# Residual and norm of the first attention spread over five head steps, and the second block's image loop written out

## The chip, the cores and the metric

One core of one Trainium2 chip runs the kernel. TensorE multiplies, VectorE, ScalarE and GpSimd do the elementwise work, SyncE issues transfers. The metric is device time of one execution in microseconds; a profiled execution also has a span, from its first to its last instruction.

## The reference

Sixteen images of 256 tokens and 512 columns pass five layers: a token mixer, then four residual layers, each followed by a layer norm. Cut to what matters here:

```python
def _layernorm(x, axis=-1, eps=1e-05):
    m = jnp.mean(x, axis=axis, keepdims=True)
    v = jnp.var(x, axis=axis, keepdims=True)
    return (x - m) / jnp.sqrt(v + eps)
...
    h = _L0_tok_ref(x, L0_tok_log_dt, L0_tok_log_w_real, L0_tok_w_imag, 512)
    h = _layernorm(h + _L0_attn_ref(h, L0_attn_w_q, L0_attn_w_k, L0_attn_w_v, L0_attn_w_o), axis=-1)
    h = _layernorm(h + _L0_ffn_ref(h, L0_ffn_weight, L0_ffn_bias), axis=-1)
    h = _layernorm(h + _L1_attn_ref(h, L1_attn_Wq, L1_attn_bq, L1_attn_Wk, L1_attn_bk, L1_attn_Wv, L1_attn_bv, L1_attn_Wo), axis=-1)
    h = _layernorm(h + _L1_ffn_ref(h, L1_ffn_rms_weight, L1_ffn_router_w, L1_ffn_w_gate, L1_ffn_w_up, L1_ffn_w_down, L1_ffn_sw_gate, L1_ffn_sw_up, L1_ffn_sw_down), axis=-1)
```

The first attention (`_L0_attn_ref`) has 16 heads of 128 columns and 4 key heads; its scores, softmax and products are causal over 256 keys. The second block is the quantised layer (`_L0_ffn_ref`) and the second attention (`_L1_attn_ref`, 16 heads of 32 columns) with both their norms. The mixture of experts (`_L1_ffn_ref`) comes last.

## The kernel before

The program runs its stages one after the other: token mixer, first attention, second block, experts, and the combination of the experts' outputs. Each stage is written engine by engine: a function per engine lists its instructions in order, and semaphores hold them against each other. There is no scheduler; what stands behind a waiting instruction on its engine waits too.

**First attention** (`attention0_loop`). `all_images` calls `step(im, s, after, before)` for 18 head steps of each image; image 0 and image 15 are written out, the 14 between them are one hardware loop (`eng.Fori`). A step holds pieces of several heads: TensorE makes the scores of head s (`sc`), the products of probabilities and values of head s-2 (`oTp`), the query projection of head s+3, the transposed probabilities of head s-1 (`pTp`), and the output projection of head s-2, which is summed over all heads in the four-byte accumulators `acc` in PSUM. Each product of float32 numbers is three products of a high and a low half (`mm3`). VectorE takes the maxima of head s (L965, result `mx`), turns the query (L895, L896), makes the low half `oTl` of head s-2 (L974), finishes the query (L899), divides the probabilities (L981, L984) and makes the low half `pTl` of the transposed ones (L990). ScalarE makes the high halves and exponentials, GpSimd adds and splits the queries.

The residual and the norm of an image are done while the next image runs, when `before` is given: at s = 1 TensorE adds the last head's output to `acc`, and VectorE runs `variance`: the residual add of `acc` into `res` (L939, twice), statistics (L942, twice), aggregation (L946, twice), and epsilon (L948). `Chain` makes each of these wait for the one before. GpSimd raises the variance to the power -0.5 at the end of its step 1 (`power`, L875), and VectorE normalises at the end of step 2 (L953, twice). SyncE then stores `res` and loads the residual of the next image into it. TensorE's first output product of an image (h = 0, in step 2) overwrites `acc`, and waits for `ln_var`, which epsilon gives.

**Second block** (`block01`). An image is a segment of 16 steps (`run_segment`); the table `PLAN` and the lags set what stands in each step. Two front segments, a loop of 7 turns over two segments each, and two back segments follow each other (`all_segments`). A segment begins, on VectorE, with the quantisation: the maximum of each row of `x1` (L1494, a TENSOR_REDUCE into `b_am`). In step 8 VectorE adds the output of the attention to the residual (L1616, `b_y`). In the loop the image's number is a register, and so are the counts that semaphores are compared with.

Of the kernel before, what the change touches and what calls it, by code (L numbers as in the profile page):

```python
# [14 lines left out]
B, S, D = 16, 256, 512  # L15
# [524 lines left out]
def attention0_loop(nc, m, wq, wk, wv, wo, rope_in, mask_in, ident_in, h0, h1):  # L540
# [40 lines left out]
    mx_ready = m.sem("mx_ready")  # L581
# [5 lines left out]
    pt_lo = m.sem("pt_lo")  # L587
    pv_ready = m.sem("pv_ready")
    ot_hi = m.sem("ot_hi")
    ot_lo = m.sem("ot_lo")  # L590
    o_done = m.sem("o_done")
    ln_chain = m.sem("ln_chain")
    ln_var = m.sem("ln_var")
    ln_rstd = m.sem("ln_rstd")
# [1 line left out]
    stored = m.sem("stored")  # L596

    head = lambda h: 0 <= h < NH
    LN_STEPS = 3
    PAIRED = NKV + 2  # L600
    products = lambda r: turn[r % 2 if r < PAIRED else 0]
    block = m.ctx.enter_context(nc.Block())
# [40 lines left out]
    def _(pe):  # L643
# [40 lines left out]
        def output(im, h):  # L684
            pe.wait_ge(ot_lo, im.n + (h + 2))
            if h == 0:
                pe.wait_ge(ln_var, im.i + 1)
            for t in range(ST):
                mm = mm3(pe, acc[t][:, :], [x[:, t * P:(t + 1) * P] for x in oT], [x[:, h, :] for x in wo],
                         h == 0, h == NH - 1)  # L690
            mm.then_inc(o_done, 1)
# [130 lines left out]
    @block.gpsimd  # L822
    def _(pool):
        pool.sem_inc(rope_lo, 2)
        pool.memset(nhalf[:, :], -0.5)

        def parts(r):
            return (kT[0][:, r, :], kT[1][:, r, :]) if r < NKV else (q[r % 2][0][:, :], q[r % 2][1][:, :])

        def add(im, r):  # L830
            u = K_UNIT[r] if r < NKV else Q_UNIT[r - NKV]
            a, b = products(r)
            pool.wait_ge(proj_used, im.u + (3 + u + 1))
            pool.tensor_tensor(a, a, b, ALU.add).then_inc(rope_sum, 1)  # L834

        def rest_of(im, r):
            hi, lo = parts(r)
            pool.wait_ge(rope_hi, im.r + (r + 1))
            pool.tensor_tensor(lo, products(r)[0], hi.bitcast(F32), ALU.subtract).then_inc(rope_lo, 1)  # L839

        def start(im):
            add(im, 0)
            add(im, 1)
            rest_of(im, 0)
            rest_of(im, 1)
            rest(im)

        def rest(im):
            add(im, 2)
            add(im, 3)  # L850
            rest_of(im, 2)
            add(im, NKV)
            rest_of(im, 3)
            rest_of(im, NKV)
            add(im, NKV + 1)

        def step(im, s, after, before):
            if s == 0:
                rest_of(im, NKV + 1)
            if head(s + 2):  # L860
                add(im, NKV + s + 2)
                rest_of(im, NKV + s + 2)
            if s == 1 and before:
                power(before)
            if after and s == NH:
                add(after, 0)
                add(after, 1)
                rest_of(after, 0)
                rest_of(after, 1)
            elif after and s == NH + 1:  # L870
                rest(after)

        def power(im):
            pool.wait_ge(ln_var, im.i + 2)
            pool.tensor_tensor(mv[:, :, 1], mv[:, :, 1], nhalf[:, :], ALU.pow).then_inc(ln_rstd, 1)  # L875

        all_images(pool, start, step, power)

    @block.vector
    def _(dve):  # L880
        dve.sem_inc(proj_used, 3)
        for first in (mx_ready, ot_lo, pt_lo, ln_var):
            dve.sem_inc(first, 1)
        dve.wait_ge(consts, 64)

# [44 lines left out]
            v_split(im, 1)  # L930
            queries(im, 1)

        def variance(im):

            ch = Chain(dve, ln_chain, im.i * LN_STEPS)
            dve.wait_ge(o_done, im.n + (NH + 1))
            dve.wait_ge(res_landed, im.i * (16 * ST) + 16 * ST)
            for t in range(ST):
                ins = dve.tensor_tensor(res[:, t, :], res[:, t, :], acc[t][:, :], ALU.add)  # L939
            ch(ins)  # L940
            for t in range(ST):
                ins = dve.bn_stats(st[:, t, :], res[:, t, :])  # L942
            ch(ins)
            carry_wait(dve, dve_passed)
            for t in range(ST):
                ins = dve.bn_aggr(mv[:, t, :], st[:, t, :])  # L946
            ch(ins)
            dve.tensor_scalar(mv[:, :, 1], mv[:, :, 1], LN_EPS, None, ALU.add).then_inc(ln_var, 1)  # L948

        def normalise(im):  # L950
# [6 lines left out]
        def step(im, s, after, before):  # L957
            n = im.n
            if head(s):
                h = s  # L960
# [10 lines left out]
            if head(s - 2):  # L971
                h = s - 2
# [5 lines left out]
            if head(s):  # L978
                h = s
# [7 lines left out]
            if head(s - 1):  # L987
                h = s - 1
                dve.wait_ge(pt_hi, n + (h + 1))
                dve.tensor_tensor(pT[1][:, :], pTp[:, 0:3 * P], pT[0][:, :].bitcast(F32), ALU.subtract)\  # L990
                   .then_inc(pt_lo, 1)
            if s == 1 and before:
                variance(before)
            if s == 2 and before:
                normalise(before)
            if after and s in (NH - 2, NH - 1):
                x_split(after, s - (NH - 2))
# [4 lines left out]
                rest(after)  # L1002

        def finish(im):
            variance(im)
            normalise(im)

# [94 lines left out]
def all_segments(eng, plan, h):  # L1102
    run_segment(Segment(-1, "front", 1), plan, h)
    run_segment(Segment(0, "front", 0), plan, h)
    with eng.Fori(0, (B - 2) // 2) as i:
        run_segment(Segment(i * 2 + 1, "all", 1), plan, h)
        run_segment(Segment(i * 2 + 2, "all", 0), plan, h)
    run_segment(Segment(B - 1, "back", 1), plan, h)
    run_segment(Segment(B, "back", 0), plan, h)

# [1364 lines left out]
```

## Time and profile before

| what | value |
|---|---|
| median of 3 runs | 3661.39 us (3650.56 to 3669.72) |
| the profiled execution | 3656.74 us |
| its span | 3654.9 us |
| TensorE, matmuls | 3000.4 us busy (82%) |
| TensorE, weight loads | 2602.3 us (71%) |
| VectorE | 2592.2 us (71%) |
| ScalarE | 1574.5 us (43%) |
| GpSimd | 960.2 us (26%) |
| mean granted TensorE clock | 0.932 of full |

Busy is the time in which an engine works on an instruction of the program; the shares are of the whole span. Weight loads run beside matmuls. A granted clock of 1.00 is 2.4 GHz, 0.50 is 1.2 GHz. Durations below come from the one profiled execution. A row of windows gives the stretch, its length, then busy time and number of instructions of TensorE, weight loads, VectorE, ScalarE and GpSimd, the granted clock, and share and rate of the transfers.

### The profile page before, as it was taken

The numbers are of one execution on the slowest core, as the hardware profiler recorded it, in microseconds if no ns is written. First come the engines' busy times: TensorE is split into PE (matmuls) and PEld (weight loads), VectorE is DVE, ScalarE is ACT, GpSimd is POOL, SyncE is SP. The second block draws the span as 40 slices with busy tenths as digits, with TensorE's granted clock in tenths as the row PEclk, the third lists the DMA queues.
The fourth block names the chain that finished last, engine by engine and source line by source line (L and its number), as shares of the span: only waits on it lengthen the run. The fifth ranks groups of instructions, "written<-read, shape, count | busy, mean of one in ns | idle before, by whom it ended". The sixth has DMA issues, their size and how long they took to land. (4 is left out here: it accounts for less than half of the span.)

```text
span 3654.9 us, 60625 instructions
## 1 busy us (share of the span) xinstructions
PE 3000.4 (82%) x18910; PEld 2602.3 (71%) x18926; DVE 2592.2 (71%) x6815; ACT 1574.5 (43%) x4548; POOL 960.2 (26%) x1195
## 2 busy tenths in 40 slices
PE   4768999999999999999679888888965788898830
PEld 4767888888888888888657777777743677777720
DVE  9976777777777777777657777777745556666635
ACT  5533343443443443444345555555543234444412
POOL 0003333333333333333222122222210712222235
PEclk9999999999999999999879989899977999999965
DMA  2220000000000000000100000000021014554535
GB/s 85 75 98 21 18 18 17 17 17 17 17 17 17 17 17 17 9 15 13 56 12 24 12 24 23 12 23 23 17 82 46 18 41 156 176 176 164 161 125 185
DMA packets 121354, 190.34 MB, mean 52 GB/s; under 512 B 74865, under 2 KB 77554, under 8 KB 115090
## 3 DMA queue, kind: packets, MB, share of 16 engines
q1 hardware_dynamic: 106642, 147.96, 12.2%
q0 software_dynamic: 14592, 41.04, 4.1%
q8 instruction: 43, 0.70, 0.1%
q14 instruction: 77, 0.63, 0.1%
HBM read 131.22 MB, written 57.75 MB: 52 GB/s over the span
## 5 line engine op out<-in xcount | busy, mean ns | idle before, releaser
L834 POOL TENSOR_TENSOR turn<-turn 128x256 f32<-128x256 f32 x272 | 200.7, 738 | 791.4 <-DVE turn L899 791.4
L430 PE MATMUL proj<-xTh,wqh 128*128 128x256 f32 x1024 | 298.9, 292 | 0.0
L431 PE MATMUL proj<-xTl,wqh 128*128 128x256 f32 x1024 | 289.6, 283 | 0.0
L432 PE MATMUL proj<-xTh,wql 128*128 128x256 f32 x1024 | 289.5, 283 | 0.0
L430 PE MATMUL acc<-woh,oTh 128*128 128x512 f32 x512 | 228.4, 446 | 65.9 <-DVE oTl L974 61.9
L965 DVE CUSTOM_DVE_ANT_0 prob<-sc,mask 128x128 f32<-128x128 f32 (+1 forms) x512 | 162.7, 355 | 152.6 <-PE sc L432 151.0
L984 DVE TENSOR_SCALAR prob<-prob,inv 128x128 f32<-128x128 f32 (+1 forms) x512 | 253.7, 535 | 9.1
L796 ACT ACTIVATE oTh<-oTp 128x256 fp32r<-128x256 f32 x256 | 98.4, 384 | 366.3 <-PE oTp L432 366.3
L1410 ACT ACTIVATE b_prob<-b_prob,b_mx 128x128 f32<-128x128 f32 (+1 forms) x512 | 227.0, 447 | 50.9 <-DVE b_mx L1588 50.1
L801 ACT ACTIVATE prob<-prob,mx 128x128 f32<-128x128 f32 (+1 forms) x512 | 226.6, 446 | 50.9 <-DVE mx L965 50.8
L839 POOL TENSOR_TENSOR ql<-turn,qh 128x256 fp32r<-128x256 f32 x240 | 177.1, 738 | 135.0 <-ACT qh L772 135.0
L1339 PE MATMUL b_oTp<-b_pTh,b_vh 128*128 128x256 f32 (+1 forms) x512 | 164.7, 322 | 55.5 <-DVE b_pTl L1595 54.9
L420 PE MATMUL kps<-vv,s 128*128 128x64 f32 x512 | 136.2, 422 | 87.8 <-DVE s L296 46.4
L432 PE MATMUL acc<-woh,oTl 128*128 128x512 f32 x512 | 205.8, 402 | 0.0
L431 PE MATMUL acc<-wol,oTh 128*128 128x512 f32 x512 | 204.6, 400 | 0.0
L431 PEld LDWEIGHTS proj<-xTl,wqh 128*128 128x128 f32 x1024 | 196.3, 192 | 0.6
L430 PEld LDWEIGHTS proj<-xTh,wqh 128*128 128x128 f32 x1024 | 196.1, 191 | 0.6
L432 PEld LDWEIGHTS proj<-xTh,wql 128*128 128x128 f32 x1024 | 195.6, 191 | 0.0
L430 PE MATMUL e_gu<-e_xTh,e_wh 128*128 128x512 f32 x496 | 193.1, 389 | 1.5 <-DVE e_xTl L2199 1.5
L431 PE MATMUL e_gu<-e_xTl,e_wh 128*128 128x512 f32 x496 | 193.0, 389 | 0.0
L432 PE MATMUL e_gu<-e_xTh,e_wl 128*128 128x512 f32 x496 | 193.0, 389 | 0.0
L420 PEld LDWEIGHTS kps<-vv,s 128*128 128x128 f32 x512 | 123.9, 332 | 89.8 <-issue 89.8
(375 smaller groups left out, 10060.3 us busy)
## 6 DMA issues: line engine op xcount, KB each, us to landing
e_wraw<-in_wexp SPq DMA_DIRECT2D x24, 1536.0 KB, 6.6
ys<-e_yb SPq DMA_DIRECT2D x23, 1024.0 KB, 5.4
h<-kout SPq DMA_DIRECT2D x16, 512.0 KB, 3.9
xs<-h SPq DMA_DIRECT2D x32, 256.0 KB, 3.0
res<-h SPq DMA_DIRECT2D x32, 256.0 KB, 3.7
h<-res SPq DMA_DIRECT2D x16, 512.0 KB, 2.8
b_x<-h SPq DMA_DIRECT2D x16, 512.0 KB, 4.0
h<-b_y SPq DMA_DIRECT2D x16, 512.0 KB, 3.0
```

Of the source, the lines that this page charges most:

```text
L420: mm = pe.matmul(kps[chunk % 4][:, h, :], s1[chunk % S_BUFS][:, h], vv[n % 2][:, j * HC + h, :], start=True, stop=one)
L430: pe.matmul(out, lhs[0], rhs[0], start=start, stop=False)
L431: pe.matmul(out, lhs[0], rhs[1], start=False, stop=False)
L432: return pe.matmul(out, lhs[1], rhs[0], start=False, stop=stop)
L796: act.activation(oT[0][:, :], oTp[:, 0:S], ACT.Copy).then_inc(ot_hi, 1)
L801: ins = act.activation(prob[h % 2][:, a:b], prob[h % 2][:, a:b], ACT.Exp, bias=mx[:, h % 2, t:t + 1], scale=-1.0, accum_out=sums[:, h % 2, ...
L834: pool.tensor_tensor(a, a, b, ALU.add).then_inc(rope_sum, 1)
L839: pool.tensor_tensor(lo, products(r)[0], hi.bitcast(F32), ALU.subtract).then_inc(rope_lo, 1)
L965: ins = dve.tensor_tensor_reduce(out=prob[h % 2][:, a:b], in0=sc[:, a:b], in1=mask[:, 2 * P - (b - a):2 * P], scale=-SCALE, scalar=BIG, op ...
L984: ins = dve.tensor_scalar(prob[h % 2][:, a:b], prob[h % 2][:, a:b], inv[:, h % 2, t:t + 1], None, ALU.mult)
L1339: mm = pe.matmul(o[:, first:S], v[seg.parity][a][:, t, cols], p[b][:, keys], start=r == 0 and t == 0 and n == 0, stop=r == 3 and t == 1 an ...
L1410: ins = act.activation(prob[s % 4][:, a:b], prob[s % 4][:, a:b], ACT.Exp, bias=mx[:, s % 4, t:t + 1], scale=-1.0, accum_out=sums[:, seg.pa ...
```

## The change

In the first attention `variance` is cut in three. The residual add stays at s = 1 and gives a new semaphore, `acc_read`, for which TensorE's first output product now waits. The statistics stand at the end of step 3, aggregation and epsilon at the end of step 4, GpSimd's power in step 5, and the normalisation at the end of step 6. `finish`, behind the last image, runs all of it in a row. In the second block the loop over 7 turns becomes a Python loop, so 14 segments are written out with the image's number as a constant.

```diff
     head = lambda h: 0 <= h < NH
-    LN_STEPS = 3
+    LN_STEPS = 2
...
             if h == 0:
-                pe.wait_ge(ln_var, im.i + 1)
+                pe.wait_ge(acc_read, im.i + 1)
...
-            if s == 1 and before:
+            if s == 5 and before:
                 power(before)
...
-        for first in (mx_ready, ot_lo, pt_lo, ln_var):
+        for first in (mx_ready, ot_lo, pt_lo, ln_var, acc_read):
             dve.sem_inc(first, 1)
...
-        def variance(im):
-
-            ch = Chain(dve, ln_chain, im.i * LN_STEPS)
+        def residual(im):
             dve.wait_ge(o_done, im.n + (NH + 1))
             dve.wait_ge(res_landed, im.i * (16 * ST) + 16 * ST)
             for t in range(ST):
                 ins = dve.tensor_tensor(res[:, t, :], res[:, t, :], acc[t][:, :], ALU.add)
-            ch(ins)
+            ins.then_inc(acc_read, 1)
+
+        def statistics(im):
+            dve.wait_ge(acc_read, im.i + 2)
             for t in range(ST):
                 ins = dve.bn_stats(st[:, t, :], res[:, t, :])
-            ch(ins)
+            ins.then_inc(ln_chain, 1)
+
+        def variance(im):
+            dve.wait_ge(ln_chain, im.i * LN_STEPS + 1)
             carry_wait(dve, dve_passed)
             for t in range(ST):
                 ins = dve.bn_aggr(mv[:, t, :], st[:, t, :])
-            ch(ins)
+            ins.then_inc(ln_chain, 1)
+            dve.wait_ge(ln_chain, im.i * LN_STEPS + 2)
             dve.tensor_scalar(mv[:, :, 1], mv[:, :, 1], LN_EPS, None, ALU.add).then_inc(ln_var, 1)
...
             if s == 1 and before:
+                residual(before)
+            if s == 3 and before:
+                statistics(before)
+            if s == 4 and before:
                 variance(before)
-            if s == 2 and before:
+            if s == 6 and before:
                 normalise(before)
...
         def finish(im):
+            residual(im)
+            statistics(im)
             variance(im)
             normalise(im)
...
-    with eng.Fori(0, (B - 2) // 2) as i:
-        run_segment(Segment(i * 2 + 1, "all", 1), plan, h)
-        run_segment(Segment(i * 2 + 2, "all", 0), plan, h)
+    for b in range(1, B - 1):
+        run_segment(Segment(b, "all", b % 2), plan, h)
```

VectorE in the first attention's loop, from the end of head step 1 into step 2, before (in brackets the semaphores that an instruction waits for; an ISA row on `sc` is a part of the maxima):

```order
L990 TENSOR_TENSOR pTl<-pTp,pTh 128x384 [waits pt_hi]
L939 TENSOR_TENSOR res<-res,acc 128x512 [waits res_landed,o_done]
L939 TENSOR_TENSOR res<-res,acc 128x512
L942 BN_STATS st<-res 128x6 [waits ln_chain]
L942 BN_STATS st<-res 128x6
L946 BN_AGGR mv<-st 128x2 [waits ln_chain]
L946 BN_AGGR mv<-st 128x2
L948 TENSOR_SCALAR mv<-mv 128x2 [waits ln_chain]
L965 ISA prob,mx<-sc,mask 128x128 [waits sc_ready,pt_ready]
```

The same place now:

```order
L996 TENSOR_TENSOR pTl<-pTp,pTh 128x384 [waits pt_hi]
L938 TENSOR_TENSOR res<-res,acc 128x512 [waits res_landed,o_done]
L938 TENSOR_TENSOR res<-res,acc 128x512
L971 ISA prob,mx<-sc,mask 128x128 [waits sc_ready,pt_ready]
L971 ISA mx 128x1
L971 ISA prob,mx<-sc,mask 128x256
```

Five instructions have left the place between the residual add and the maxima of head 2. VectorE from the end of step 3 into step 4, now (before, the maxima stood right behind `pTl`):

```order
L990 TENSOR_SCALAR prob<-prob,inv 128x256
L996 TENSOR_TENSOR pTl<-pTp,pTh 128x384 [waits pt_hi]
L944 BN_STATS st<-res 128x6 [waits acc_read]
L944 BN_STATS st<-res 128x6
L971 ISA prob,mx<-sc,mask 128x128 [waits sc_ready,pt_ready]
```

The two statistics have come here, ahead of the maxima of head 4. VectorE in the second block, at the end of the loop's body, before (the first two rows are the last work of a body, the next two its end; the row maximum L1494 then stands first in the body):

```order
L1588 ISA b_mx 128x1
L1595 TENSOR_TENSOR b_pTl<-b_pTp,b_pTh 128x384 [waits b_pt_hi]
L1105 REGISTER_ALU
L1105 COMPARE_AND_BRANCH
L1588 ISA b_prob,b_mx<-b_sc,b_mask 128x128 [waits b_sc_ready,b_pt_ready]
```

The end of the second segment and the start of the third, now:

```order
L1599 ISA b_mx 128x1
L1606 TENSOR_TENSOR b_pTl<-b_pTp,b_pTh 128x384 [waits b_pt_hi]
L1505 TENSOR_REDUCE b_am<-b_x 128x2 [waits b_x1_landed]
L1506 TENSOR_SCALAR b_am<-b_am 128x2 [waits b_fq_chain]
L1507 RECIPROCAL b_rs<-b_am 128x2 [waits b_fq_chain]
```

The register arithmetic and the branch are gone; the row maximum follows `b_pTl` directly. (Rows of the order carry the line numbers of their own kernel.)

## Rows read from the trace of the kernel before

**Rows 1.** Windows, first attention: two images, low stretch (busy us by engine; granted clock).

```profile
846.75:941.54 94.79, 88.80 (x610) 81.21 (x609) 72.75 (x218) 38.00 (x120) 30.02 (x41) 0.98 0.07 17
941.54:1035.26 93.72, 87.42 (x610) 79.72 (x609) 72.57 (x219) 38.24 (x120) 30.02 (x41) 1.00 0.07 17
885.31:888.72 3.41, 3.41 (x17) 3.21 (x16) 3.01 (x10) 0.52 (x2) 0.73 (x1) 0.50 0.12 44
```

**Rows 2.** VectorE's timeline, short image, steps 1 to 4: start, us, instruction.

```profile
973.55 1.27 DVE L939 TENSOR_TENSOR res<-res,acc 128x512 f32<-128x512 f32 x2
...
974.86 1.28 DVE L942 BATCH_NORM_STATS2 st<-res 128x6 f32<-128x512 f32 x2
...
976.85 0.29 DVE L965 CUSTOM_DVE_ANT_0 prob<-sc,mask 128x128 f32<-128x128 f32 x1
...
978.40 0.42 DVE L974 TENSOR_TENSOR oTl<-oTp,oTh 128x256 fp32r<-128x256 f32 x1
...
980.70 1.35 DVE L953 TENSOR_SCALAR res<-res,mv 128x512 f32<-128x512 f32 x2
...
981.97 0.28 DVE L965 CUSTOM_DVE_ANT_0 prob<-sc,mask 128x128 f32<-128x128 f32 x1
...
986.55 0.29 DVE L965 CUSTOM_DVE_ANT_0 prob<-sc,mask 128x128 f32<-128x128 f32 x1 [0.65 <-PE sc L432]
```

**Rows 3.** TensorE's timeline, same image (in brackets: idle before, releaser).

```profile
973.69 0.39 PE L430 MATMUL oTp<-pTh,vh 128*128 128x256 f32 x1 [1.04 <-DVE pTl L990]
...
978.95 0.49 PE L430 MATMUL acc<-woh,oTh 128*128 128x512 f32 x1 [2.55 <-DVE oTl L974]
...
980.44 0.22 PE L430 MATMUL sc<-kTh,qh 128*128 128x128 f32 x1
...
983.99 0.50 PE L430 MATMUL acc<-woh,oTh 128*128 128x512 f32 x1 [0.24 <-DVE oTl L974]
...
985.48 0.22 PE L430 MATMUL sc<-kTh,qh 128*128 128x128 f32 x1
```

**Rows 4.** Windows of the second block, cut at the first add into b_y.

```profile
1932.79:1986.33 53.54, 48.96 (x341) 40.85 (x344) 39.77 (x136) 30.24 (x101) 12.01 (x11) 0.87 0.07 21
1986.33:2040.20 53.87, 46.37 (x341) 38.21 (x344) 39.73 (x136) 30.13 (x101) 12.01 (x11) 0.94 0.06 20
2040.20:2089.78 49.58, 43.83 (x341) 35.56 (x342) 39.48 (x135) 29.91 (x101) 12.04 (x11) 1.00 0.06 21
2089.78:2146.50 56.72, 49.95 (x341) 41.54 (x343) 39.81 (x135) 30.24 (x101) 12.02 (x11) 0.85 0.06 19
2146.50:2196.82 50.32, 44.98 (x341) 37.03 (x342) 39.51 (x135) 30.04 (x101) 12.02 (x11) 0.97 0.06 21
2196.82:2252.92 56.10, 48.92 (x341) 40.95 (x343) 39.90 (x136) 30.25 (x101) 12.01 (x11) 0.88 0.06 19
2252.92:2304.85 51.93, 46.41 (x341) 37.83 (x343) 39.60 (x135) 30.14 (x101) 12.03 (x11) 0.93 0.07 21
```

**Rows 5.** VectorE's timeline, the row maximum: inside a body, then behind a turn.

```profile
2066.57 1.21 DVE L1494 TENSOR_REDUCE b_am<-b_x 128x2 f32<-128x1024 f32 x1
...
2118.86 1.22 DVE L1494 TENSOR_REDUCE b_am<-b_x 128x2 f32<-128x1024 f32 x1 [2.63 <-issue]
```

**Rows 6.** VectorE's waits, second block: total us, times, longest.

```profile
DVE b_am L1494 <- issue: 15.6, 6, 2.6
...
DVE b_prob L1588 <- issue: 0.2, 1, 0.2
```

**Rows 7.** SyncE's timeline: the load of the row.

```profile
2104.67 0.38 SPq L1229 DMA_DIRECT2D b_x<-h  x1
```

**Rows 8.** Transfers, 1867 to 2010 us: instruction pages; time to landing.

```profile
q14 instruction: 7, 0.06, 0.1%
...
b_x<-h SPq DMA_DIRECT2D x2, 512.0 KB, 4.0
```

**Rows 9.** TensorE's timeline in the long image, the first output product.

```profile
884.14 0.49 PE L430 MATMUL acc<-woh,oTh 128*128 128x512 f32 x1 [2.54 <-DVE oTl L974]
```

More of the change, by code:

```diff
@@ L591, in attention0_loop @@
     o_done = m.sem("o_done")
+    acc_read = m.sem("acc_read")
     ln_chain = m.sem("ln_chain")
```

## The prediction

> **What bounds the kernel now.** I read the page first: the span is 3654.9 us, and no engine is busy for more than 82% of it, so the time is a sum of stages. Two stages are touched: the first attention, 16 images, and the second block, 16 images. I then cut each into one window per image, read the two instruction timelines at the places the diff names, and last the waits and the instruction fetches.
>
> In the first attention an image takes 94.79 us when TensorE's granted clock falls once in it and 93.72 us when it does not [rows 1]; of the 14 windows, 10 are of the long kind (94.79 to 95.07) and 4 of the short. Both hold a stall, which the short image shows without the clock's part. In head step 1 VectorE adds the previous image's residual, makes its statistics, aggregates them, and only then takes the maxima of head 2, at 976.85 [rows 2]. TensorE therefore stands for 2.55 us before the first output product of the image, waiting for oTl, the low half of the head's output, which VectorE could only make after those maxima [rows 3]. At the end of step 2 VectorE normalises (980.70, 1.35 us), and the maxima of head 3 come late once more, with 0.24 us of TensorE idle behind them [rows 2, 3]. In an undisturbed step VectorE has 0.65 us to spare: it waits that long for the scores (986.55) [rows 2].
>
> In the second block I cut the windows where VectorE starts the first add into b_y, in the middle of a segment. The loop runs 7 times over two segments, so it turns 6 times, and every second window holds a turn. These six are 53.87 us, then 56.72, 56.10 and again (to 0.04) 56.7, 56.1, 56.7; the seven without are 53.54, 49.58, 50.32, 51.93 and again 50.3, 51.9, 50.3 [rows 4]. Means: 56.04 and 51.13.
>
> **What a turn costs.** At the turn VectorE stands for 2.63 us with no semaphore to blame ("issue") ahead of the maximum of the next image's row; between the two segments of one body the same instruction follows without a gap [rows 5]. It happens six times, 15.6 us together, and nowhere else does VectorE wait for issue by more than 0.2 us [rows 6]. It isn't the load of the row: b_x for it was issued at 2104.67 and takes 4.0 us, so it was there some 8 us before the gap of 2116.2 to 2118.86 [rows 5, 7, 8]. So it is the loop itself, and with the loop written out it goes.
>
> A rule stands against that reading. The Trainium skill, "Advanced Engine Details and Errata", section Control Flow Timing, prices a compare-and-branch at about 108 ns and an unconditional one at about 51 ns; by it six turns would be an estimated 1 us, and writing the loop out would win next to nothing there. The trace shows 2.63 us at such a turn, and the measurement decides.
>
> **The change, part by part.** First the attention, in the short image's times [rows 2, 3].
>
> Removed from between steps 1 and 2: statistics, aggregate and epsilon. The residual add ends at 973.55 + 1.27 = 974.82. The maxima may then start at about 974.90 instead of 976.85: 1.95 us earlier. The scores they read are older than that (TensorE was by then in the products that ended in its 2.55 us idle). oTl moves from 978.40 to 976.45 and ends at 976.87; TensorE starts its output product at about 977.0 instead of 978.95, so about 0.6 us of its idle stays, and the earlier 1.04 us (waiting for pTl) stays whole. TensorE's new wait, acc_read, is given at 974.82, before oTl, so it holds nothing up.
>
> Removed from step 2: the normalisation. Scores to maxima is 1.07 us in an undisturbed step (985.48 to 986.55) and 1.53 us in step 3 (980.44 to 981.97), so 0.46 us goes.
>
> Added to the end of step 3: the statistics, 1.28 us; to step 4: aggregate and epsilon, 0.71 us at most (974.86 + 1.28 = 976.14 to 976.85); to step 6: the normalisation, 1.35 us. Each stands ahead of the next head's maxima, which oTl and then TensorE wait for. Price of 1.35 us: 0.46 us as measured in step 3 now, or 1.35 - 0.65 = 0.70 us if only the spare time hides it. I take 0.55, and for 1.28 us 0.50 (bounds 0.39 and 0.63). The 0.71 us is hidden in the 0.65 us but for 0.05. GpSimd's power moves from step 1 to step 5 and stands behind the two operations of its step, so nothing waits in its queue. The store of the image and the reload of its residual move four steps of 4.6 us (981.97 to 986.55) later; they are needed again at the next image's step 1, most of an image on, so they stay hidden; if that cover were gone, the whole transfer would stand before the residual add.
>
> Sum for one image: -1.95 - 0.46 + 0.50 + 0.05 + 0.55 = -1.31 us; 15 images have a predecessor: -19.7 us. Bounds per image: with the cheap prices -1.56, with the dear ones -1.02.
>
> The clock: the low stretch, at 1.2 instead of 2.4 GHz, begins in the long image at 885.31 [rows 1], 1.2 us behind the end of the same idle there, 2.54 us at 884.14 [rows 9]; the idle of 1.04 us [rows 3] stands ahead of it in the short image too, whose clock stays high. With at most 1.04 us and, apart from it, 0.6 us left, I take it to stay high in all: 94.79 - 93.72 = 1.07 us in 10 of 14, so about 11 of 15 images: -11.5 us. Attention together: -31 us.
>
> The second block: nothing but the six turns and the arithmetic on the loop's register goes. Six windows from 56.04 to 51.13: 6 x 4.91 = -29.5 us. About half of it is the stall itself, the rest is TensorE's clock, which falls in more of the windows with a turn (0.85 and 0.88, once 0.94, against 0.93 to 1.00, once 0.87) [rows 4]. Bounds: two windows of one clock (0.94 and 0.93) differ by 53.87 - 51.93 = 1.94 us, so without any clock gain 6 x 1.94 = -11.6 us; and if all 13 windows ran as the one of clock 1.00, 13 x 49.58 = 644.5 us stand against 694.1 us: -49.6 us.
>
> Added: code to fetch. While the second block's front and first body ran for the first time (1867 to 2010 us), queue 14 fetched 7 pages of code [rows 8], and VectorE's six issue waits all stand at turns [rows 6]. All fourteen segments will now run like that, so I price it at nothing; the cover is the work of each engine while the next page comes.
>
> Total: -31.2 - 29.5 = -60.7 us. The profiled execution took 3656.74 us, of which 1.8 us lie outside the span, so it would take about 3596 us; the median of the runs shown is 4.7 us higher than that execution, and on it the forecast is 3661.4 - 60.7 = 3600 us.
>
> **The rivals.** *The clock gains nothing.* The low stretches come back on other idle: in the second block the windows without a turn show them too, where the phase decides. Then 19.7 + 11.6 = 31 us remain: 3630 us. Against it: short and long images differ by the clock alone, and the cause of the drop shrinks by three quarters.
>
> *The stall isn't the turn's.* If VectorE paused there for something of the row maximum itself, it would pause in the written-out code too, and only the attention's 31.2 us remain: 3630 us. Against it: the same instruction has no gap in the middle of the body [rows 5]. By the rule of the Trainium skill named above ("Advanced Engine Details and Errata", Control Flow Timing) the turn is cheap too, and the time comes out much the same.
>
> *The second block runs at full clock throughout.* -31.2 - 49.6: 3581 us. For it: one window shows it; against: six of seven windows without a turn do not.
>
> *The moved pieces cost their full length.* If VectorE's spare 0.65 us were needed for what follows, steps 3, 4 and 6 would give back 1.28 + 0.71 + 1.35 = 3.34 us against 2.41 us: +0.93 us per image, +14 us, and with that idle the low clock might stay; with the second block's -29.5 the time is 3646 us, no change that can be told. Against it: the normalisation at step 2 costs 0.46 us now, not 1.35.
>
> *Slower: the written-out code starves VectorE.* Queue 14 brought 7 pages in 143 us; at that pace fourteen segments, some 714 us, take 35. If each held VectorE for the 2.63 us of a turn, that is +92 us, less 15.6 us for the turns and 31.2 us of the attention: 3706 us. It decides for slower from 47/35 = 1.3 us a page. Against it: rows 6 list no such wait in the straight passages.
>
> **How the numbers follow.** Forecast 60%, clock gains nothing 18%, full clock 9%, full length 6%, not the turn's 3%, starved 4%. The predicted time is the forecast's, 3600 us. The range goes from just under the full-clock case, 3578, to just over the two at 3630, 3632; what is left out is the full-length and the starved case and the tails of the others, about 2 in 10. A measurement of this kernel tells about 0.5% (18 us) from no change. Faster by more: the forecast, full clock and the two at 3630, 0.90; within: 0.06; slower: the starved one, 0.04.
>
> **What would show it.** In the profile of the changed kernel: first-attention images of about 92.4 us with clock 1.00; TensorE's idle before the first output product near 0.6 us; small waits of about 0.5 us for oTl in steps 4 and 7; no "issue" wait of VectorE before the row maximum; second-block windows all between 49.6 and 54 us with no alternation; several times the code pages fetched. I am wrong if the issue wait appears at other places, if the attention's windows still alternate, or if the waits in steps 4 to 7 come near the full lengths of the moved work.

## The result, and the profile after

| | before | after |
|---|---|---|
| median, same chip | 3663.84 us (3650.56 to 3669.72, 4 runs) | 3573.26 us (3570.94 to 3578.30, 4 runs) |
| span of the profiled execution | 3654.9 us | 3570.5 us |
| mean granted TensorE clock | 0.932 | 0.951 |

The ratio is 0.976, 95% interval 0.973 to 0.9789: faster, and below the range's lower end of 3578 us.

Where it came from is seen by cutting both traces at two instructions: the first row maximum of the second block, and its last add into b_y. VectorE's timeline of the kernel before, then of the changed one, shows the first cut.

```profile
1822.92 1.22 DVE L1494 TENSOR_REDUCE b_am<-b_x 128x2 f32<-128x1024 f32 x1 [0.38 <-DMA b_x<-h]
```

```profile
1785.89 1.22 DVE L1505 TENSOR_REDUCE b_am<-b_x 128x2 f32<-128x1024 f32 x1 [0.55 <-DMA b_x<-h]
```

The attention is 1822.92 - 1785.89 = 37.0 us shorter (forecast 31.2). From there to the start of the last add into b_y it was 887.0 us and is now 837.1 us: 49.9 us less (forecast 29.5). What follows takes 2.5 us more; no edit of this or of any run below touches it, and over all of them it is between 942 and 957 us. So -37.0 - 49.9 + 2.5 = -84.4 us, the difference of the spans. Both terms were too small, the second by 20 us.

**Attention.** One image of the changed kernel (windows; columns as in [rows 1]):

```profile
917.00:1009.10 92.10, 87.70 (x611) 79.81 (x609) 72.45 (x218) 38.46 (x121) 29.99 (x41) 1.00 0.07 17
```

It is 1.62 us shorter than the short image of before [rows 1], and images 1 to 14 lie within 92.03 to 92.12 us, all at clock 1.00. VectorE's timeline of the same image shows the pieces that were moved:

```profile
957.43 1.27 DVE L938 TENSOR_TENSOR res<-res,acc 128x512 f32<-128x512 f32 x2
958.62 0.28 DVE L971 CUSTOM_DVE_ANT_0 prob<-sc,mask 128x128 f32<-128x128 f32 x1
...
967.12 1.27 DVE L944 BATCH_NORM_STATS2 st<-res 128x6 f32<-128x512 f32 x2
968.31 0.27 DVE L971 CUSTOM_DVE_ANT_0 prob<-sc,mask 128x128 f32<-128x128 f32 x1
...
972.14 0.23 DVE L951 BATCH_NORM_AGGREGATE mv<-st 128x2 f32<-128x6 f32 x2
972.87 0.29 DVE L971 CUSTOM_DVE_ANT_0 prob<-sc,mask 128x128 f32<-128x128 f32 x1
```

The residual add keeps the maxima back by 958.62 - 957.43 = 1.19 us, the statistics by 968.31 - 967.12 = 1.19 us, the aggregate and epsilon by 0.73 us. The maxima begin 0.08 us before the piece ahead of them ends: instructions of VectorE overlap, and a pair costs less than its busy time of 1.27 us. TensorE's timeline, with its idle time in brackets, answers to [rows 3]:

```profile
960.71 0.49 PE L430 MATMUL acc<-woh,oTh 128*128 128x512 f32 x1 [0.43 <-DVE oTl L980]
...
970.31 0.50 PE L430 MATMUL acc<-woh,oTh 128*128 128x512 f32 x1 [0.22 <-DVE oTl L980]
...
984.60 0.50 PE L430 MATMUL acc<-woh,oTh 128*128 128x512 f32 x1 [0.32 <-DVE oTl L980]
```

Ahead of the first output product 0.43 us is left of 2.55 us; behind the statistics and the normalisation 0.22 and 0.32 us are new.

**Second block.** Windows cut as in [rows 4]: one of the ordinary kind, the one exception, and all 13 together, with the 13 of before first.

```profile
1932.79:2626.91 694.12, 614.59 (x4409) 507.93 (x4424) 515.93 (x1756) 391.90 (x1313) 156.28 (x143) 0.91 0.06 20
```

```profile
2041.71:2091.14 49.43, 43.79 (x341) 35.60 (x340) 39.42 (x135) 29.92 (x101) 12.04 (x11) 1.00 0.07 22
2289.20:2340.91 51.71, 46.33 (x343) 37.85 (x342) 39.53 (x135) 30.13 (x101) 12.04 (x11) 0.93 0.07 21
1892.98:2538.61 645.63, 572.79 (x4411) 466.40 (x4423) 512.77 (x1756) 389.38 (x1313) 156.58 (x143) 0.99 0.07 22
```

The 13 windows take 645.63 us in place of 694.12 us: 48.5 us less. There is no alternation: eleven are 49.4 to 49.7 us, one is 50.07 us, and one, at clock 0.93, is 51.71 us. The row maximum follows without a gap (VectorE's timeline; compare [rows 5]):

```profile
2117.32 0.55 DVE L1606 TENSOR_TENSOR b_pTl<-b_pTp,b_pTh 128x384 fp32r<-128x384 f32 x1
2117.79 1.21 DVE L1505 TENSOR_REDUCE b_am<-b_x 128x2 f32<-128x1024 f32 x1
```

### The profile page after: what moved, and what is told of

It reads as the page before. It is cut to its first block and busy times, and to the rows that moved or that the text cites. A ratio compares the mean times of both kernels' runs of the same rounds, so it can differ in the third digit from the quotient of the medians.

```text
span 3570.5 us, 58942 instructions
## 1 busy us (share of the span) xinstructions
PE 2948.6 (83%) x18910; PEld 2546.8 (71%) x18926; DVE 2584.9 (72%) x6815; ACT 1577.0 (44%) x4548; POOL 959.7 (27%) x1195
## 5 line engine op out<-in xcount | busy, mean ns | idle before, releaser
L1350 PE MATMUL b_oTp<-b_pTh,b_vh 128*128 128x256 f32 (+1 forms) x512 | 155.8, 304 | 43.4 <-DVE b_pTl L1606 42.8
```

The costliest lines, as they stand in the source:

```text
L1350: mm = pe.matmul(o[:, first:S], v[seg.parity][a][:, t, cols], p[b][:, keys], start=r == 0 and t == 0 and n == 0, stop=r == 3 and t == 1 an ...
```

## The experiments

All ran against the kernel before on the same chip; its medians there were 3657 to 3660 us. The changed kernel did not run beside them, so what a run adds to it or takes from it is read in the stage that was edited, and not from the two medians alone.

**One part alone.** The first run keeps the old loop of the second block and changes the attention; the second does the reverse to the kernel before.

```diff
-    for b in range(1, B - 1):
-        run_segment(Segment(b, "all", b % 2), plan, h)
+    with eng.Fori(0, (B - 2) // 2) as i:
+        run_segment(Segment(i * 2 + 1, "all", 1), plan, h)
+        run_segment(Segment(i * 2 + 2, "all", 0), plan, h)
```

> The attention's part alone: residual, statistics and norm spread over the steps as in the changed kernel, the second block's loop kept. If the two parts are independent, this takes away what the attention's images lost between the two profiles, about 37 us: some 3627 us against 3664, attention images of 92.1 us, and second-block windows that alternate as before (56 with a turn, 51 without). If the two parts work on each other, through the clock, the second block's windows change too.

> The second block written out, the attention as before. If independent: about 50 us less than before, 3614 us, second-block windows of 49.4 us at clock 1.00 nearly throughout. If the clock in the written-out block was a lucky phase of the changed kernel's start, the other start here gives windows near 51 us instead and a gain of 30 us, 3634 us.

Attention alone: 3626.72 us (3624.26 to 3628.63), ratio 0.9909 (0.9892 to 0.9926). Loop alone: 3616.41 us (3615.03 to 3617.79), ratio 0.9881 (0.9865 to 0.9898). In the traces the first has the second block of before to 0.04 us, a window with a turn as before [rows 4]; the second has that of the changed kernel:

```profile
2057.26:2113.99 56.73, 50.18 (x342) 41.55 (x342) 39.83 (x135) 30.24 (x101) 12.04 (x11) 0.85 0.06 19
1898.76:2592.84 694.08, 615.39 (x4422) 507.05 (x4423) 516.14 (x1755) 391.94 (x1313) 156.33 (x143) 0.91 0.06 20
```

```profile
1931.45:2576.62 645.17, 572.92 (x4424) 465.27 (x4422) 513.01 (x1755) 389.20 (x1313) 156.66 (x143) 0.99 0.07 22
```

The first row maximum of the second block starts at 1786.35 us with the attention alone (changed kernel 1785.89) and at 1821.81 us with the loop alone (before 1822.92). So in the traces each stage has its own change's time whatever the other does, and the 48.5 us are the loop's alone: no lucky phase that the attention handed on. The medians add up less well: the gains are 32.9 and 43.2 us, together 76.1 us, against 90.6 us for the whole change. The stages behind, which no edit touches, took 949 and 955 us in these two profiles, against 945 us before.

**What of the loop it is.** Theory S was that the six stalls cause the low clock, theory C that the loop's register code does. Six stalls of VectorE in the written-out code, and a loop with only two turns inside it:

```diff
                 if part == 0:
+                    if seg.b in (3, 5, 7, 9, 11, 13):
+                        dve.tensor_scalar(ftmp[:, :], ftmp[:, :], 1.0, None, ALU.mult)
+                        dve.tensor_scalar(fraw[:, :], fraw[:, :], 1.0, None, ALU.mult)
```

```diff
-    for b in range(1, B - 1):
+    with eng.Fori(0, 3) as i:
+        for k in range(4):
+            run_segment(Segment(i * 4 + (k + 1), "all", (k + 1) % 2), plan, h)
+    for b in range(13, B - 1):
```

> The changed kernel with two idle multiplications on VectorE, about 2.4 us, ahead of the row maximum at the six places where the loop turned. Theory S (the turns' stalls alone lowered the clock, also in the windows without a turn): windows with a stall go to 55 to 57 us, and those without back to 50 to 52; 3610 to 3620 us. Theory C (the loop's code, with its counts in registers, made the small idles longer in every window, and that lowered the clock): windows without a stall stay at 49.4, those with one go up by 2.4 to 4.9; 3588 to 3602 us.

> The second block as a loop of three turns over four segments, and the last two segments written out: two turns back instead of six, but the loop's code with registers in twelve segments. Theory S: about 8 us for each turn, 3589 us, windows away from a turn at 49.4 to 49.6. Theory C: every window in the loop at 50 to 52 us, 3595 to 3602 us. Both expect the issue wait of 2.6 us at the two turns.

Six stalls: 3599.01 us (3597.72 to 3605.85), in C's range. Two turns: 3590.36 us (3582.11 to 3601.30), a range that holds both forecasts; its profile is of the fastest execution. The windows tell more: beside the stalls they stay at 49.4 to 50.1 us, where S had 50 to 52, and in the loop without a turn at 49.6 us, where C had 50 to 52. Neither theory holds alone. Windows with and without a stall, and all 13, in the written-out code:

```profile
2150.20:2203.40 53.20, 46.25 (x344) 38.15 (x342) 41.79 (x137) 30.11 (x101) 12.02 (x11) 0.94 0.06 21
2203.40:2252.82 49.42, 43.84 (x344) 35.61 (x342) 39.44 (x136) 29.89 (x101) 12.04 (x11) 1.00 0.07 23
1894.06:2562.87 668.81, 590.25 (x4424) 483.58 (x4422) 526.77 (x1767) 389.87 (x1313) 156.27 (x143) 0.96 0.07 22
```

and without and with a turn in the loop of four segments:

```profile
1992.09:2041.71 49.62, 43.98 (x342) 35.60 (x342) 39.52 (x135) 29.93 (x101) 12.05 (x11) 1.00 0.07 23
2041.71:2094.39 52.68, 46.23 (x342) 38.28 (x342) 39.80 (x135) 30.05 (x101) 12.04 (x11) 0.94 0.07 22
```

Stalls bring back 668.81 - 645.63 = 23.2 us of the 48.5 us, all in their own windows. Loop code by itself costs 0.2 us a window, at full clock. TensorE's idle tells what is still missing. At the old turn, and 14 us later, in the run with the attention alone:

```profile
2089.57 0.58 PE L1351 MATMUL b_oTp<-b_pTh,b_vh 128*128 128x256 f32 x1 [3.59 <-DVE b_pTl L1607]
2103.96 0.38 PE L1351 MATMUL b_oTp<-b_pTh,b_vh 128*128 128x256 f32 x1 [1.50 <-DVE b_pTl L1607]
```

and with a stall in the written-out code:

```profile
2181.67 0.40 PE L1350 MATMUL b_oTp<-b_pTh,b_vh 128*128 128x256 f32 x1 [2.96 <-DVE b_pTl L1609]
2194.92 0.39 PE L1350 MATMUL b_oTp<-b_pTh,b_vh 128*128 128x256 f32 x1 [1.33 <-DVE b_pTl L1609]
```

The old turn leaves TensorE idle for 3.59 us, the stall for 2.96 us; and the later idle is 1.50 us in every segment of loop code, but 1.33 us in written-out code. In five of the six old windows with a turn the clock is low twice. In the one shown (windows of the run with the attention alone, clock 0.50) it falls 1.2 us before the end of the first idle and again 1.5 us behind the end of the second:

```profile
2088.39:2098.63 10.24, 9.06 (x47) 7.66 (x48) 6.92 (x27) 5.69 (x21) 0.73 (x1) 0.50 0.00 1
2105.45:2112.28 6.83, 6.83 (x37) 6.18 (x36) 4.22 (x15) 5.29 (x18) 0.73 (x1) 0.50 0.00 0
```

**Both differences, one by one.** To the six stalls comes a third operation of 640 columns (longer stalls); and small VectorE operations behind the aggregate of every segment, which lengthen the later idle: one of one column beside the short stalls, two and then four of 64 beside the longer ones.

```diff
                         dve.tensor_scalar(fraw[:, :], fraw[:, :], 1.0, None, ALU.mult)
+                        dve.memset(spare[:, :], 0.0)
...
                 stats(0, seg.b + 2, z)
+                for k in range(4):
+                    dve.tensor_scalar(ftmp[:, 64 * k:64 * (k + 1)], ftmp[:, 64 * k:64 * (k + 1)], 1.0, None, ALU.mult)
```

> The written-out kernel with the six stalls of the run with six stalls (time there 3599 us), and one more VectorE operation of one column behind the aggregate in every segment of the second block, which makes TensorE's idle of 1.32 us there about 0.1 to 0.17 us longer, as it is in the loop (1.50 us). Theory I, the second low stretch in the old windows comes only where a stall and this longer idle fall together: low stretches return 16 to 19 us behind the row maximum, windows with a stall go to 55 to 57 us, and the time to 3615 to 3625 us. Rival: the 0.1 us only adds itself, 14 x 0.1 to 0.2 = 2 us: 3599 to 3603 us; then the rest of the loop's cost is in the turn itself, which stops other engines than VectorE too.

> The written-out kernel with the six stalls of VectorE again (3599 us), each longer by one operation that fills 640 columns, estimated 0.4 to 0.7 us, so that TensorE's idle there goes from 2.96 us to the 3.5 to 3.7 us that it is at a turn of the old loop. Theory L, the length of the stall decides: the low clock behind it gets longer (10.24 us in place of 6.83 us) and a second low stretch comes behind the next idle of the segment; the six windows go from 53.6 to 55.5 to 57 us, the neighbours from 49.5 to 50 to 52 us, and the time to 3612 to 3624 us. Rival: it adds its own length alone, 6 x 0.4 to 0.7 = 2.4 to 4.2 us: 3600 to 3604 us.

> The written-out kernel with the six longer stalls (3609 us), and two more VectorE operations of 64 columns behind the aggregate in every segment of the second block, one more than in the run with stalls and delay, where one alone left TensorE's idle at 1.32 us in 12 of 13 windows. The idle should now be 1.45 to 1.6 us in every segment, as it is in all kernels with the loop's code (1.50 us). Theory I, the second low stretch comes where that idle follows soon on a stall: it returns 18 to 19 us behind the row maximum, windows with a stall go from 54 to 55 us to 56 to 58 us, and the time to 3618 to 3632 us. Rival: only the added 0.13 to 0.25 us a segment, 14 of them, 2 to 4 us: 3610 to 3614 us.

> As the run with long stalls and a delay (3609 us), with four of the small VectorE operations per segment in place of two. One left TensorE's idle there at 1.32 us, two made it 1.40 us, so four should make it 1.5 to 1.65 us, at or above the 1.50 us of the loop's code. Theory I, the length of this idle behind a stall is what brings the second low stretch: it comes 16 to 19 us behind the row maximum in most windows with a stall, these go to 56 to 58 us, and the time to 3618 to 3632 us. Rival, the idle's length is not what the loop's code has over the written-out code: only the added length, 14 x 0.1 to 0.25 us = 1.4 to 3.5 us on 3609 us: 3609 to 3614 us.

Short stalls and one operation: 3600.08 us (3595.31 to 3603.10); but the idle stayed at 1.32 to 1.34 us in all windows but one, so it decides nothing. Longer stalls: 3609.26 us (3605.71 to 3609.57), between the two forecasts. Longer stalls and two operations: 3609.29 us (3606.16 to 3614.25); the idle came to 1.40 us only (in one of the 13 windows to 1.54 us, without effect). Longer stalls and four operations: 3630.60 us (3628.74 to 3637.48), as theory I said; with that the kernel with the loop written out is no faster than the one that keeps it (3626.72 us). The run with longer stalls, its two kinds of window with a stall, and the 13 together:

```profile
2156.35:2210.47 54.12, 46.01 (x343) 38.01 (x342) 42.34 (x139) 30.12 (x101) 12.01 (x11) 0.94 0.06 21
2259.87:2315.11 55.24, 47.60 (x343) 38.99 (x342) 42.32 (x138) 30.12 (x101) 12.01 (x11) 0.91 0.06 20
1898.90:2573.02 674.12, 587.22 (x4411) 480.11 (x4422) 530.21 (x1773) 389.96 (x1313) 156.22 (x143) 0.96 0.07 21
```

Its idles, on TensorE's timeline: the stall's is now the turn's, the later one is not.

```profile
2188.43 0.39 PE L1351 MATMUL b_oTp<-b_pTh,b_vh 128*128 128x256 f32 x1 [3.58 <-DVE b_pTl L1611]
...
2201.97 0.39 PE L1351 MATMUL b_oTp<-b_pTh,b_vh 128*128 128x256 f32 x1 [1.32 <-DVE b_pTl L1611]
```

With four operations: windows with and without a stall, the 13 together, and a second low stretch; then the idles.

```profile
1941.23:1998.07 56.84, 49.86 (x343) 41.62 (x342) 42.84 (x142) 30.25 (x101) 12.14 (x11) 0.85 0.06 20
1998.07:2048.50 50.43, 44.91 (x343) 37.06 (x342) 39.90 (x140) 30.05 (x101) 12.12 (x11) 0.97 0.07 22
1891.51:2582.98 691.47, 608.27 (x4411) 502.96 (x4422) 535.58 (x1826) 391.91 (x1313) 157.60 (x143) 0.92 0.07 21
2095.20:2102.03 6.83, 6.83 (x37) 6.15 (x37) 4.59 (x19) 4.16 (x15) 0.73 (x1) 0.50 0.00 0
```

```profile
2080.62 0.39 PE L1351 MATMUL b_oTp<-b_pTh,b_vh 128*128 128x256 f32 x1 [3.58 <-DVE b_pTl L1613]
...
2094.48 0.39 PE L1351 MATMUL b_oTp<-b_pTh,b_vh 128*128 128x256 f32 x1 [1.61 <-DVE b_pTl L1613]
```

Here the second low stretch is back, 0.7 us behind the start of the product that ended an idle of 1.61 us, and with it the windows of before: 56.84 and 50.43 us against 56.72 and 50.32 us [rows 4], 691.47 of 694.12 us in all. At 1.40 us it did not come (674.40 us); at 1.61 us it did, in four of the six segments with a stall and in two of the seven without. Of the 17.35 us between the longer stalls alone (674.12 us) and these 691.47 us some 4 us are the operations' own length: a window at clock 1.00 takes 49.7 us with them and 49.4 us without. The loop's 1.50 us lies between 1.40 and 1.61 us; the next run has it, with stalls, in loop code.

**Stalls in loop code.** The loop of three turns, with the short stall in the third segment of each turn and in segment 13 (against the loop of four segments; the stall itself is that of the six stalls):

```diff
-            run_segment(Segment(i * 4 + (k + 1), "all", (k + 1) % 2), plan, h)
+            seg = Segment(i * 4 + (k + 1), "all", (k + 1) % 2)
+            seg.stall = k == 2
+            run_segment(seg, plan, h)
...
```

> The loop of three turns over four segments (two turns inside it, 3590 us), with VectorE's stall of two operations in the third segment of each turn and in segment 13, so that a stall or a turn stands in every second segment, as turns did in the old loop, and all is loop code. Theory I, frequent stalls and the loop's code together bring the second low stretch of a segment: windows of 55 to 57 us where a stall or turn stands, 50 to 52 us beside them, the time 3610 to 3625 us. Rival: each stall costs what it costs in the written-out code, (53.6 - 49.5) x 4 = 16 us: 3604 to 3608 us, neighbours at 49.6 us.

3605.10 us (3595.72 to 3613.35), which the rival had (3604 to 3608); but not all of its neighbours are at 49.6 us. The window behind one with a stall, the low stretch at its end, and the idle ahead of that:

```profile
1995.81:2049.38 53.57, 48.98 (x341) 40.85 (x343) 39.72 (x136) 30.23 (x101) 12.03 (x11) 0.87 0.07 21
2040.68:2047.51 6.83, 6.83 (x38) 6.27 (x36) 4.39 (x15) 4.99 (x17) 0.73 (x1) 0.50 0.01 2
```

```profile
2039.35 0.39 PE L1357 MATMUL b_oTp<-b_pTh,b_vh 128*128 128x256 f32 x1 [1.50 <-DVE b_pTl L1616]
```

Three segments next to a stall or turn have a low stretch behind the idle of 1.50 us, which no segment of loop code in the run without these stalls has. The places are not those that theory I named: it expected 55 to 57 us where a stall or turn stands, and those windows are 52.39 to 54.88 us, none with a second stretch; the three beside them are 53.6 us. A stall is not needed either, nor 1.50 us. In the run with two turns, the last of the 13 windows has neither stall nor turn, and its clock falls behind an idle of 1.32 us (window of 52.09 us, clock 0.90; TensorE's timeline, then the low stretch):

```profile
2536.13 0.39 PE L1353 MATMUL b_oTp<-b_pTh,b_vh 128*128 128x256 f32 x1 [1.32 <-DVE b_pTl L1609]
...
2537.17:2544.00 6.83, 6.83 (x38) 6.28 (x38) 4.54 (x19) 4.40 (x15) 0.72 (x1) 0.50 0.00 0
```

The idle's length alone doesn't decide, then: of the segments with 1.50 us or more some have the second stretch and some have not, and what sets that apart stays open. One rival was not tested: every longer idle also moved the work behind it, and no run moved that work alone.

**Why a turn stalls.** The attention's loop turns too, 13 times, without an issue wait of VectorE or of TensorE's matmuls. With two images to a turn its body is twice as long:

```diff
-    with eng.Fori(0, B - 2) as i:
-        image(i + 1)
+    with eng.Fori(0, (B - 2) // 2) as i:
+        image(i * 2 + 1)
+        image(i * 2 + 2)
```

> The changed kernel, but the first attention's loop runs 7 times over two images instead of 14 times over one: the body is twice as long (about 606 instead of 303 VectorE instructions; the second block's old body of two segments had 422), and the loop turns 6 times instead of 13. Theory F, the stall at a turn is code of a body too long to stay on the chip, fetched afresh: VectorE waits for issue by 2.5 to 2.7 us at each of the 6 turns, instruction pages arrive on the queues during the first attention, where none do now, and with the low clock that follows each stall the time is 3588 to 3605 us. Rival B, the stall is something of the second block's segments and not of code length: no such wait, no pages, 3570 to 3576 us.

3604.88 us (3601.86 to 3609.17): 32 us slower than the changed kernel. In the profile 19.7 us of that lie ahead of the first row maximum of the second block, in the six images with a turn (94.5 to 96.9 us for 92.1). The pages came, as transfers from 500 to 1750 us show, first of the changed kernel, then of this one (packets, MB):

```profile
q8 instruction: 3, 0.05, 0.0%
q14 instruction: 2, 0.02, 0.0%
```

```profile
q8 instruction: 79, 1.29, 0.4%
q14 instruction: 72, 0.59, 0.2%
```

The wait for issue, though, is TensorE's, where I had said VectorE's (waits of its matmuls and of its weight loads: total us, times, longest):

```profile
PE sc L430 <- issue: 7.4, 4, 2.0
PEld sc L430 <- issue: 14.5, 12, 2.4
```

TensorE also waits at the turns of four segments, where the old body of two did not hold it. There VectorE waits too (its waits in that block follow):

```profile
2070.08 0.47 PE L1333 MATMUL b_sc<-b_kTh,b_qTh 32*128 32x128 f32 x2 [3.19 <-issue]
```

```profile
DVE b_am L1508 <- issue: 5.1, 2, 2.6
```

In the kernel before, two pages arrive around VectorE's wait of 2116.2 to 2118.86 us [rows 5] (transfers, 2115.5 to 2119 us):

```profile
q14 instruction: 2, 0.02, 1.9%
```

So a stall at a turn is code fetched anew. For TensorE it goes with the length of its own body: this is 2 x 1219 = 2438 instructions for two images [rows 1] and 4 x 684 = 2736 for four segments (matmuls and weight loads of a window), and it waits; at 1219 and 1368 it does not. For VectorE length alone does not show it: it waits at the turns of two segments, but not at those of two images, whose body is longer (2 x 218 instructions against 136 + 135, as the windows count them). At the turn at 772 us it waits for 3.0 us for scores that TensorE makes late, and pages come on queue 14 as well, so a fetch of its own may be hidden; that is not shown. The Trainium skill, "Runtime: NRT & Kernel Launch", section Instruction fetch mechanics, says that a taken branch to code outside what an engine holds must wait for a fetch, while straight code is read ahead, and gives TensorE room for 2048 instructions. The traces agree on both sides of that number, no wait at 1368 and a wait at 2438, with matmuls and weight loads alone counted.

**A faster version.** The moved work cut finer (statistics by halves in steps 3 and 4, aggregate in 5, power in 6, normalisation by halves in 7 and 8); or, in its place, the low half made ahead of the turned products in steps 2, 4 and 7; and the finer cut with the second half of the residual add too moved to step 2:

```diff
...
             if s == 3 and before:
                 statistics(before)
             if s == 4 and before:
+                statistics_2(before)
+            if s == 5 and before:
                 variance(before)
-            if s == 6 and before:
+            if s == 7 and before:
                 normalise(before)
+            if s == 8 and before:
+                normalise_1(before, 1)
```

```diff
-            if head(s + 2):
+            late = before and s in (2, 4, 7)
+            if head(s + 2) and not late:
                 rope_turned(im, Q_UNIT[s + 2], NKV + s + 2)
...
+            if head(s + 2) and late:
+                rope_turned(im, Q_UNIT[s + 2], NKV + s + 2)
```

```diff
+            if s == 2 and before:
+                residual_1(before, 1, acc_read1)
             if head(s + 2):
                 rope_straight(im, Q_UNIT[s + 2], NKV + s + 2)
```

> The changed kernel, with the moved work cut finer in the first attention: the statistics of one half in step 3 and of the other in step 4, the aggregate in step 5, the power in step 6, the normalisation's halves in steps 7 and 8. If each head step has 0.66 us of VectorE time to spare, as the wait for the scores shows, a half of the statistics (0.60 us) costs nothing and the halves of the normalisation (0.82 and 0.46 us) cost at most 0.16 us: of the 0.44 and 0.52 us an image that the changed kernel pays, 0.80 to 0.96 us go, 12 to 14 us over 15 images: 3559 to 3562 us. If a piece costs its length wherever it stands, the time stays at 3573 us.

> The changed kernel, but in head steps 2, 4 and 7 of the first attention, those behind a moved piece, VectorE makes the low half of the head's output ahead of the two turned products of the rotary embedding instead of behind them (0.87 us earlier at most). If TensorE's 0.43, 0.22 and 0.32 us of idle ahead of those output products are all that the lateness costs, they go: 0.97 us an image, 14 to 15 us in all, 3558 to 3561 us. Rival: the lateness stays in VectorE's queue and only moves to the next thing it makes (the transposed probabilities' low half or the next maxima): 3568 to 3573 us.

> The finely spread kernel (3562 us), in which now the second half of the residual add too moves, from the end of head step 1 to step 2 behind the low half of the head's output, with a semaphore of its own for the second half of the output product. The maxima of step 2 and the low half then come 0.60 us earlier, TensorE's idle of 0.43 us ahead of the first output product goes, and the added 0.60 us in step 2 fit into VectorE's spare 0.66 us: 0.43 us an image less, 6 us, 3554 to 3557 us. Rival: the second half of the product now waits for the late half of the residual, and the time stays at 3560 to 3563 us.

Finer cut: 3561.83 us (3557.28 to 3569.45), ratio 0.974 (0.9709 to 0.9771). Low half first: 3559.91 us (3558.94 to 3565.99), ratio 0.9732 (0.9705 to 0.9759). Finest: 3559.06 us (3556.28 to 3563.42), ratio 0.9734 (0.9717 to 0.975). One image of each:

```profile
943.76:1035.10 91.34, 87.42 (x610) 79.75 (x610) 72.81 (x218) 38.21 (x120) 29.95 (x41) 1.00 0.07 17
```

```profile
945.90:1037.30 91.40, 87.51 (x611) 79.77 (x610) 72.47 (x218) 38.25 (x120) 29.91 (x41) 1.00 0.07 17
```

```profile
578.40:669.40 91.00, 87.42 (x611) 79.76 (x610) 72.77 (x218) 38.12 (x120) 29.94 (x41) 1.00 0.07 17
```

The finer cut takes 92.10 - 91.34 = 0.76 us off an image (0.80 to 0.96 expected): a piece below VectorE's spare 0.66 us is nearly free. Low half first takes 0.70 us of the 0.97, the residual's half another 0.34 us of 0.43, so that the time stays above the 3554 to 3557 us expected: in both, part of the lateness only moves on, to the low half `pTl`, for which TensorE now waits where it did not. The last is 14 us below the changed kernel by the medians, 11.2 us by the spans (3559.3 us). In the three profiles the first row maximum of the second block comes 13.0, 9.7 and 17.0 us earlier than in the changed kernel. By the times the interval of the last still touches that of the changed kernel, and the three finer kernels cannot be told apart.

## Why the prediction was wrong, step by step

- **The turn's stall goes with the loop.** Right: no issue wait is left at the row maximum, and VectorE has none over 0.2 us elsewhere. "So it is the loop itself" needs the addition that it is a loop whose code must be fetched again: the attention's loop turns without a wait.
- **Six windows from 56.04 to 51.13.** This is the step that failed. I took the seven windows without a turn as what a window costs by itself, and the low clock in them as their own. The trace had one window at 49.58 us and clock 1.00 [rows 4], and the rival "full clock throughout" priced that at 49.6 us, with 9%. Without turns eleven of the 13 run like that: 48.5 us less, where this step had 29.5. The stalls, put back, cost 23 us (short) and 28.5 us (long); of the other 20 us all but 2.7 came back when the stall and a longer idle, 1.61 us for the loop's 1.50 us, stood together, some 4 us of it the added operations' own length. Which of the two low stretches comes in which segment stays open.
- **Attention, -1.31 us an image.** Mechanism right, size off: 1.62 us, or 24 us over 15 images. The maxima follow 1.19 us behind the residual's start, where I had 1.27 + 0.08, and the statistics and the normalisation make their steps 0.44 and 0.53 us longer (5.02 and 5.12 us for 4.58), where I had 0.50 and 0.55; TensorE's new waits are 0.22 and 0.32 us where I had named about 0.5.
- **The clock in the attention, -11.5 us.** Right: the images are all at 1.00. The trace of before has eleven low stretches in the images behind the first, as I had: 11.8 us. By difference 37.0 - 24.3 = 12.7 us are left for it; a twelfth stretch, at 315 us, lies in image 0, where nothing was moved, and some runs with the changed attention have it too.
- **Code to fetch costs nothing.** Right in time. "Several times the code pages" was wrong: 1.81 MB in 144 pages in place of 1.33 MB in 120, and on queue 14 even fewer (67 for 77), as the loop had fetched code at its turns.

## What to carry to other kernels

Where windows alternate, the quiet ones are not the price without the disturbance: look for the best window at full clock and ask whether the others are disturbed by what their neighbours hold. A loop's turn costs no wait while its code need not be fetched again (its register code still cost 0.2 us a segment here); where it must, write it out, and count the low clock that follows each stall as well as the stall. Move work in pieces smaller than the idle time that is to hide them.

## What the runs showed of the hardware

TensorE's clock can fall twice for one stall: with an idle of 3.6 us it goes low for 6.83 or 10.24 us, and then an idle that leaves it high in an undisturbed segment (1.50 us, clock 1.00 in nine windows of the loop of four segments) takes it down for another 6.83 us, in five of six segments with a turn. In the written-out code with six stalls the second stretch stayed away where that idle was 1.32 or 1.40 us, and came in four of six segments where it was 1.61 us: 0.2 us a segment, some 3 us of work, moved the 13 windows by 17 us (674.40 to 691.47 us). The length is not the whole rule: one segment without a stall had it behind 1.32 us, and segments with 1.50 us and a shorter stall did not.
